# Value products placed behind the scores in two attention stages of a one-core kernel

## What was changed

In `sa` and `ca`, not in `xl`: TensorE runs `pv` before the slot's projections and transposes, directly behind the scores, where it ran it behind the second projection; ScalarE runs `att` before it takes out the slot's projections, where it ran it behind the first two. In all three stages with 64-wide heads VectorE normalises the next input at the end of slots 4 (input) and 5 (context), where it did so in slots 5 and 6.

```diff
@@ ScalarE, turn of attn
+                        due_v = behind(s, b, before, i, LAG_V)
+                        if due_v and due_v[0].name != "xl":
+                            att(*due_v)
+                            due_v = None
                         for job in jobs[:2]:
                             if not job[0].on_dve(job[2]) or job[2][0] == "C":
                                 evac(*job)
-                        if due_v := behind(s, b, before, i, LAG_V):
+                        if due_v:
                             att(*due_v)
@@ VectorE, turn of attn
-                        if upcoming and FROM - 1 <= i <= FROM:
-                            normed(*upcoming, i - FROM + 1)
+                        if upcoming and FROM - 2 <= i <= FROM - 1:
+                            normed(*upcoming, i - FROM + 2)
@@ TensorE, turn of attn
                         if s and i % 2 == 0:
                             scores(s, b, i)
+                        due_v = behind(s, b, before, i, LAG_V)
+                        if due_v and due_v[0].name != "xl":
+                            pv(*due_v, s is not None)
+                            due_v = None
                         for job in jobs[:1]:
                             project(*job)
                         if due_t := behind(s, b, before, i, LAG_T):
                             turned(*due_t)
                         for job in jobs[1:2]:
                             project(*job)
-                        if due_v := behind(s, b, before, i, LAG_V):
+                        if due_v:
                             pv(*due_v, s is not None)
```

## What the kernel has to compute

```python
def attention(x, ctx, ng, nbv, ncg, ncb, wq, wkv, wo, bo, rel_emb):
    xn = layer_norm(x, ng, nbv)
    cn = layer_norm(ctx, ncg, ncb)
    q = xn @ wq
    k, v = jnp.split(cn @ wkv, 2, axis=-1)
    q, k, v = (heads(q, n), heads(k, m), heads(v, m))
    sim = jnp.einsum('bhnd,bhmd->bhnm', q, k)
    sim = (sim + rel_pos_bias(rel_emb, n, m)) * SCALE
    attn = jax.nn.softmax(sim, axis=-1)
    out = jnp.einsum('bhnm,bhmd->bhnd', attn, v)
    return out.transpose(0, 2, 1, 3).reshape(b, n, NUM_HEADS * HEAD_DIM) @ wo + bo
```

## Baseline

| what | us |
|---|---|
| median of 3 runs | 1891.42 |
| the profiled execution's own time | 1892.81 |
| its span in the profile | 1890.7 |
| PE (TensorE matmul) busy | 1639.0 (87%) |
| DVE (VectorE) busy | 1018.0 (54%) |
| ACT (ScalarE) busy | 893.1 (47%) |
| POOL (GpSimd) busy | 670.9 (35%) |
| idle of PE before the transposes of probabilities, on the eviction of the value product, whole kernel (ps_turned L1913 <-ACT att_T L965) | 18.6 |
| mean of one copy of transposed probabilities (DVE L1202, probs_T<-ps_turned) | 0.423 |

### One profiled run, no edit

The page is one execution under the profiler, slowest core; times in us unless marked ns, Lnnn a source line. Parts: engine busy times, 40 slices in busy tenths (PEclk is TensorE's granted clock), DMA queues, the critical chain, the costliest instruction groups (busy, mean ns, idle before and its releaser), DMA issues.

```text
span 1890.7 us, 44522 instructions
## 1 busy us (share of the span) xinstructions
PE 1639.0 (87%) x12684; PEld 1222.3 (65%) x12684; DVE 1018.0 (54%) x3550; ACT 893.1 (47%) x2785; POOL 670.9 (35%) x972
## 2 busy tenths in 40 slices
PE   4899989999999894778999889999999996868886
PEld 3677767777777583555666656666666664746664
DVE  1444455555555412875777455555555554457765
ACT  1444444444444331445666455555555552236664
POOL 0222222222222201554555354545454552024433
PEclk8899999999999996987999899999999998989998
DMA  7910003000000112000000143324343431000000
GB/s 181 187 35 0 0 9 126 9 8 8 8 8 0 66 41 72 1 1 22 23 20 14 56 131 98 107 84 127 98 111 93 126 108 45 0 19 19 18 12 20
DMA packets 72665, 99.94 MB, mean 53 GB/s; under 512 B 10264, under 2 KB 69502, under 8 KB 72062
## 3 DMA queue, kind: packets, MB, share of 16 engines
q1 hardware_dynamic: 72574, 98.78, 19.1%
HBM read 63.20 MB, written 35.56 MB: 52 GB/s over the span
## 4 chain that ended last, share of the span: by engine, by line
PE 33%; issue 10%; DVE 6%; ACT 5%; DMA 3%; POOL 2%; DVEq 1%; SPq 0%; ACTq 0%; POOLq 0%
PE ps_job L1673 11%; PE ps_four L1673 7%; DMA skew_xl<-bd_stage 3%; PE ps_out L1822 3%; PE ps_four L1786 2%; PE ps_turned L1802 2%; PE ps_turned L1913 2%; PE ps_turned L1932 2%; ACT v L1033 2%; PE ps_four L1905 1%; PE ps_out L1946 1%; ACT w L965 1%; PE ps_out L1673 1%; POOL bd_stage L828 1%; DVE kT L1202 1%
## 5 line engine op out<-in xcount | busy, mean ns | idle before, releaser
L863 POOL TENSOR_SCALAR probs<-probs,rr 112x375 f32<-112x375 f32 (+1 forms) x384 | 203.0, 529 | 643.8 <-DVE rr L1504 643.8
L1129 ACT ACTIVATE probs<-biased,mx 112x375 f32<-112x375 f32 (+1 forms) x384 | 205.5, 535 | 401.5 <-DVE mx L1499 381.9
L1202 DVE COPY probs_T<-ps_turned 125x336 f32<-125x336 f32 (+1 forms) x384 | 162.5, 423 | 142.3 <-PE ps_turned L1913 139.7
L895 POOL TENSOR_SCALAR v<-v,rr 112x375 f32<-112x375 f32 x256 | 148.9, 600 | 214.1 <-DVE rr L1366 214.1
L1499 DVE CUSTOM_DVE_ANT_0 biased<-ps_four,w 112x375 f32<-112x375 f32 x256 | 138.7, 542 | 143.0 <-PE ps_four L1905 141.4
L1033 ACT ACTIVATE v<-w,mx 112x375 f32<-112x375 f32 x256 | 154.2, 607 | 96.0 <-DVE mx L1355 95.7
L828 POOL TENSOR_TENSOR bd_stage<-bd_stage,content_mask 112x486 f32<-112x486 f32 x128 | 167.9, 1330 | 87.7 <-DVE bd_stage L1305 87.7
L1913 PE MATMUL ps_turned<-ident,probs 112*125 112x112 f32 (+1 forms) x896 | 172.7, 286 | 19.7 <-ACT att_T L965 18.6
L1913 PEld LDWEIGHTS ps_turned<-ident,probs 112*125 112x125 f32 (+1 forms) x896 | 123.6, 182 | 62.2 <-issue 29.2
L1905 PE MATMUL ps_four<-kT,qz 64*112 64x375 f32 (+1 forms) x768 | 144.9, 455 | 10.6 <-DVE mx L1499 10.6
L1932 PE MATMUL ps_turned<-probs_T,v 125*64 125x112 f32 (+1 forms) x1792 | 130.0, 272 | 0.0
(11 more groups left out here) (237 smaller groups left out, 3815.1 us busy)
## 6 DMA issues: line engine op xcount, KB each, us to landing
skew_xl<-bd_stage SPq DMA_DIRECT2D x128, 212.6 KB, 2.8
w<-skew_xl SPq DMA_DIRECT2D x128, 164.1 KB, 2.7
ctx_in<-in_ctx SPq DMA_DIRECT2D x32, 375.0 KB
skew_ca<-ff_out SPq DMA_DIRECT2D x1, 3402.0 KB, 38.6
w<-skew_ca SPq DMA_DIRECT2D x1, 2625.0 KB, 24.1
region_b<-in_L_xattn_sa_wkv SPq DMA_DIRECT2D x1, 2048.0 KB, 9.9
region_a<-in_L_xattn_ca_wkv SPq DMA_DIRECT2D x1, 2048.0 KB, 30.0
region_b<-in_L_xattn_ff_w SPq DMA_DIRECT2D x2, 1024.0 KB, 6.4
```

The costliest lines, as they stand in the source:

```text
L863: nc.gpsimd.tensor_scalar(pb[0:S, k, 0:s.NK], pb[0:S, k, 0:s.NK], rr[0:S, k:k + 1], 1.0, ALU.mult, ALU.mult).then_inc(sems["normed"], 1)
L895: nc.gpsimd.tensor_scalar(pb8[0:S, k, :], pb8[0:S, k, :], rr8[0:S, k:k + 1], 1.0, ALU.mult, ALU.mult).then_inc(sems["normed"], 1)
L1129: nc.scalar.activation(pb[0:S, k, 0:s.NK], tb[0:S, i % 2, 0:s.NK], ACT.Exp, bias=mx[0:S, k:k + 1], scale=-1.0, accum_out=rs[0:S, k:k + 1]) ...
L1202: return nc.vector.tensor_copy(out, in_)
```

## Forecast, written ahead of the run

The prediction took TensorE to bound both stages. Its gains of 8 us waits in sa, 13 clock, 10 waits in ca and 2 new neighbours summed to 33 us, giving 1858 us, range 1840 to 1879.

## On the chip

Change in run time: -1.5%.

The change makes the kernel faster by 1.5%: 1863.57 us median of 4 runs (1861.12 to 1867.50) beside 1895.37 us (1885.86 to 1899.47) for the kernel before on the same chips; the ratio is 0.985, 95% interval 0.981 to 0.989. The profiled executions have spans of 1865.4 and 1890.7 us.

The account below looks back on a forecast made before the run.

Parts of the forecast that it names:

- The gap in self attention: Turns of sa: of 1.6 us waits for eviction and normalised input, 1.1 would go; 8 us over seven turns.
- The clock: Behind the gap in sa the clock falls to 0.50, costing 2 us; it would stay up, 13 us altogether.
- The waits in cross attention: In ca, waits of 1.2 us for normalised context and 0.6 us for its low half: 10 of 11.7 us go.
- the way to a slower kernel: In 128 pairs the early value product waits 0.42 us for VectorE's copy: 54 us, 1912 us; slower by over 1% 0.03.
- The moved value products: Transposes and projections follow each other without 64-wide products between: a few tenths of a us per pair at most, 2 us.

## Review

### Why the prediction was right, and where it was not

A sequence is 16 slots, one per head, and two neighbouring slots make a pair; in slot 6 the next sequence's input is transposed, in slot 7, in cross attention, its context. Times per sequence are of middle sequences. I forecast 1858 us in a range of 1840 to 1879, and 1863.57 us was measured. The main cause is the order of the two 64-wide stages' work: with value product and eviction moved alone the kernel takes 1863.96 us, with the earlier normalisation alone 1881.12 us, with neither about 1894 us. Added up from times per sequence, the gain in the two stretches (30.8 us in the traces) is about 8 us of waits in self attention, 11 of clock that no longer falls behind them and 15 from the order inside the slot pairs, less what the uneven first and last turns kept back. The earlier normalisation has a share in cross attention alone: with it that stretch takes 345.4 us in the trace, without it 352.2, too little to see in the whole times, which differ by up to 12 us from run to run of one kernel.

- **The gap in self attention: right.** I said that TensorE stands 1.3 us per sequence because ScalarE empties four copies of the transposed input ahead of the value product, and that 1.1 us would go. With only that eviction put back behind the copies, a sequence of self attention is 1.15 us longer. Some 0.36 us of waiting stay. That the earlier input helps there too was wrong: alone it leaves the sequence at 27.82 us (27.80 before), as the eviction is then waited for instead.
- **The clock: right, a little too large.** I put 13 us on the clock, which before fell to 0.50 (1.2 GHz) behind each gap. It now stays at 1.00 through the middle of the stage, and two turns with the same gap, one followed by a fall and one not, differ by 1.60 us, so 11 us over seven turns. The Trainium skill, "TensorE: Matmul & The Clock Gate", section "What's actually happening", says that recent activity sets the clock, which is either full or half; the trace agrees with both (0.50 in the windows of 1 us, and a fall only behind an idle stretch). But that the clock would stay up, as it does behind cross attention's gaps of 1.2 us, did not hold everywhere: behind cross attention's new wait of 1.67 us it fell in two of seven turns, at 1.6 us each (47.33 instead of 45.74 us).
- **The waits in cross attention: this step failed.** I counted 10 us for the waits for the normalised context and its low half. Both did go. In their place TensorE waits 1.67 us per sequence for VectorE's copy of head 4's probabilities, since the value product shares their PSUM bank, and VectorE takes that copy only after the context's low half, and that only after ScalarE's eviction. The turn of a sequence, slots 6 to 9, gained 0.54 us, not 1.4: slots 6 and 7 fell from 5.04 to 3.87 us, slots 8 and 9 rose from 6.89 to 7.52. Over seven turns that is 4 us, and the two turns with a fallen clock take 3 of them back. With VectorE's copy put first, slots 8 and 9 take 6.70 us, which shows that this order makes the wait. My forecast named a wait of the early value product for this very copy as the way to a slower kernel, and gave it little chance. It had the right resource; I dismissed it by looking at a middle pair, where the copy is early, and not at the turn, where VectorE is behind.
- **The moved value products: mis-sized.** I gave 2 us to their new neighbours. With the value product back between transposes and projections, and all else as changed, self attention takes 0.99 us more per sequence (3.01 us per pair beside 2.82 and 2.91), and six pairs of cross attention 35.42 us beside 34.35. Against the kernel before, those six pairs gained 1.20 us. Seven sequences of each make about 15 us. What the timeline shows: next to a 64-wide product the first weight load does not run ahead of its matmul; scores and value products side by side make one such border less per pair, worth 0.10 us at the border and 0.09 us in the projection's first block. That the place costs this is shown by the run; that the width is the reason is read from the timeline and was not isolated. The Trainium skill, "TensorEngine Tiling (Array Packing)", section "Key Properties", says that a change of tiling mode drains TensorE; the traces agree with a loss at each border (0.24 us in front of the value product beside 0.14 us in front of the projection).
- **The sum held because two errors cancelled, which is luck**: some 9 us too many on cross attention's waits, 13 too few on the order. Nor does the closeness of 5.6 us say much: the stages behind the two, which the forecast left out, took between 1224.8 and 1248.7 us in seven traces of this kernel and its variants. What is left over went where I had counted seven equal turns: self attention's first gained 0.9 us and the one into cross attention nothing. The stretch of self attention gained 21.2 us and that of cross attention 9.6 us. 2.2 us were lost before the first sequence's end, where one stop of TensorE with no releaser in the profile took 6.6 us instead of 1.8 while the weights streamed in.

### What to carry to other kernels

It is worth trying to put products that use half of TensorE's width beside each other: here one border less per pair saved 0.1 to 0.2 us, though no wait showed it, and over two stages that came to some 15 us, more than the 8 us of the visible gap. Before moving an instruction earlier, look up each thing it waits for at the slowest place of the loop and not at a typical one; the producer's own queue order is part of the dependency, and moving one copy ahead of another there can be worth more than the original change. A gap of TensorE may cost more than its length: here 1.15 us of waiting cost up to 2.75 us with the clock that fell behind it.

### What the hardware showed that I had not expected

The same gap of 1.7 us in 5 was followed by a fallen clock in some turns of one execution and not in others (0.66 and 1.00 in the 5 us behind it), so one kernel shows both 25.23 and 26.83 us a sequence. And while the DMA share was between 0.9 and 1.05, from 70 to 80 us, TensorE stopped once in the middle of a projection for 1.6 to 6.6 us in all seven traces, each time with no releaser. The stop began between 72.5 and 76.0 us, but its end keeps a distance: a 16 KB transfer of the DMA queue that loads instructions (q8) stands between 74.8 and 76.9 us in each trace, and TensorE goes on 2.4 to 2.7 us behind it (75.2 and 77.68 us in the kernel before, 76.65 and 79.30 after). That points to TensorE waiting for its own instructions behind the bulk loads; no run tests it.
